# State space chunks in one straight program, ternary weights made beside a projection, and a feed-forward layer fused with its norms

## The diff under test

`mamba_chunk`, `load_chunk` and `masked_decays` go; `ssm` takes their place, one stage for all eight chunks without a loop. Ten iterations each start chunk i, continue chunk i-1 and end chunk i-2. Tiles that live across iterations are doubled, each kind of product has one PSUM bank, and slices are read in place. The mask of the spans is applied to the small gram matrix instead (`cb`). The output goes into `xbc`, the residual sum into `x`.

`ternary_weights` runs the output projection and the quantisation in one stage. `layernorm` gives its last product to GpSimd. `net` replaces the last network, the norm before it, the norm after it, the store and the load: one stage. It reads the accumulator `acc` of the delta rule, so the copy to `x` goes. Its up and gate products have two pairs of banks where they had three.

```diff
 layernorm:
-                        dve.tensor_tensor(x[:, :, v * W:(v + 1) * W], d[:, v % 3, :, :],
-                                          mid(inv[:, :], KT), ALU.mult).then_inc(written, 1)
+            def _(pool):
+                for g in range(G):
+                    pool.wait_ge(inv_ready, g + 1)
+                    pool.tensor_tensor(x[:, :, g * W:(g + 1) * W], d[:, g % 3, :, :],
+                                       mid(inv[:, g % 2, :], KT), ALU.mult).then_inc(written, 1)
+def ternary_weights(nc, k, banks, whole, weights, sources, project, add):
...
+            def _(pe):
+                for s in range(N // W * KT):
+                    if s == 3:
+                        pe.wait_ge(sized, 3)
+                        pe.matmul(banks[4][:, 0:3], k.ones[:, :], size[:, :], start=True, stop=True).then_inc(summed, 1)
+                    if s >= 4:
+                        pe.wait_ge(added, s - 3)
+                    project(pe, s, banks[s % 4]).then_inc(out_ready, 1)
...
+            def _(dve):
+                for s in range(N // W * KT):
+                    if s == 3:
+                        dve.wait_ge(summed, 1)
...
+                    dve.wait_ge(out_ready, s + 1)
+                    add(dve, s, banks[s % 4]).then_inc(added, 1)
+                    for op in range(2 * (s - 3), min(2 * (s - 2), 9)) if s >= 3 else ():
...
+def net(nc, k, banks, src, x, part, weights, loads, scales, out):
+    norms = [("in", 0), ("in", 1), ("in", 2), ("out", 0), ("in", 3), ("out", 1), ("out", 2), ("out", 3)]
...
+                mean("in", 0)
+                variance("in", 0)
+                pe.wait_ge(loaded, 80)
+                pe.wait_ge(zeroed, 1)
+                for g in range(G):
+                    pe.wait_ge(normed, in_x(g))
+                    for f in range(FT):
+                        s = g * FT + f
+                        if s >= 2:
+                            pe.wait_ge(hidden, s - 1)
+                        for i in range(2):
+                            for c in range(KT):
+                                mm = pe.matmul(banks[2 * (s % 2) + i][:, :], weights[i][:, c, f * P:(f + 1) * P],
+                                               x[:, c, cols(g)], start=c == 0, stop=c == KT - 1)
+                        mm.then_inc(products, 1)
+                        if f == 0 and g:
+                            down(g - 1)
+                        if f == 1 and g + 1 < G:
+                            mean("in", g + 1)
+                        if f == 2 and g:
+                            mean("out", g - 1)
+                        if f == 3 and g + 1 < G:
+                            variance("in", g + 1)
+                        if f == 4 and g:
+                            variance("out", g - 1)
+                down(G - 1)
+                mean("out", G - 1)
+                variance("out", G - 1)
...
+def ssm(nc, k, banks, t, x):
+    z_bank, span, gram_bank, x_bank, off_bank, diag_bank, state_bank = banks[0], k.psum[:, 1:3, :], *banks[3:8]
...
+        def _(pool):
...
+            for i in range(NC + 1):
+                for b in range(B):
+                    if i < NC - 1:
+                        pool.wait_ge(xdt_ready, at(i, b) + 1)
...
+                    if 1 <= i < NC:
+                        pool.wait_ge(off_ready, at(j, b) + 1)
...
+                    if i + 1 < NC:
+                        decays(i + 1, b)
+                    if i >= 1:
+                        pool.wait_ge(y_added, at(j, b) + 1)
...
+                        pool.tensor_tensor(y, y, t.xd[:, j % 2, b, :], ALU.add).then_inc(y_summed, 1)
...
+                        pool.wait_ge(z_gated, at(j, b) + 1)
+                        pool.tensor_tensor(y, y, t.sz[:, j % 2, b, :], ALU.mult).then_inc(y_gated, 1)
...
+        def _(pe):
...
+            def gate(i, b):
+                since(pe, z_gated, at(i, b))
...
+            for i in range(NC + 2):
+                new, mid_, old = i < NC, 1 <= i <= NC, i >= 2
+                if new:
+                    grams(i)
+                if mid_:
+                    off(i - 1, 0)
+                if new:
+                    turn_x(i, 0)
+                    spans(i, 0)
+                if mid_:
+                    diag(i - 1, 0)
+                if new:
+                    turn_x(i, 1)
+                if mid_:
+                    off(i - 1, 1)
+                if new:
+                    spans(i, 1)
+                if old:
+                    turn_y(i - 2, 0)
+                if mid_ and i < NC:
+                    state(i - 1, 0)
+                if new:
+                    gate(i, 0)
+                if mid_:
+                    diag(i - 1, 1)
+                if old:
+                    turn_y(i - 2, 1)
+                if mid_ and i < NC:
+                    state(i - 1, 1)
+                if new:
+                    gate(i, 1)
...
+        def _(act):
+            for i in range(NC + 1):
+                if i < NC:
+                    for b in range(B):
+                        act.wait_ge(spans_ready, at(i, b) + 1)
...
+                    for b in range(B):
+                        act.wait_ge(z_ready, at(i, b) + 1)
...
+                if i >= 1:
+                    for b in range(B):
+                        act.wait_ge(y_gated, at(j, b) + 1)
...
+                    act.activation(t.sd[:, 0, :], t.ss[:, :], ACT.Sqrt, scale=1.0 / DI, bias=k.eps5[:, :]).then_inc(std_ready, 1)
...
+        def _(dve):
...
+            for i in range(NC + 2):
...
+                if old:
+                    j = i - 2
+                    dve.wait_ge(std_ready, j + 1)
+                    dve.reciprocal(t.sd[:, 1, :], t.sd[:, 0, :]).then_inc(inv_ready, 1)
...
+                if mid_:
+                    take_diag(i - 1, 0)
...
-            with nc.Fori(0, NC - 1) as i:
-                mamba_chunk(nc, k, banks, t, x, i, i + 1)
-            mamba_chunk(nc, k, banks, t, x, NC - 1, None)
+            ssm(nc, k, banks, t, x)
 delta:
-                dve.tensor_copy(x[:, :, :], t.acc[:, :, :])
```

More of the change, by code:

```diff
@@ L43 @@
 FT = -(-FF // P)
+NET = ([P, KT, FT * P], [P, KT, FT * P], [P, FT, D])
 HK, HV = 16, 32
@@ L206, in ffn @@
+                        dve.reciprocal(inv[:, v % 2, :], std[:, v % 2, :]).then_inc(inv_ready, 1)
+            @block.gpsimd
+            def _(pool):
[3 more added lines that the diff above has]
+                                       mid(inv[:, g % 2, :], KT), ALU.mult).then_inc(written, 1)
+def ffn(nc, k, banks, x, part, weights):
+    G, parts = N // W, 2
     with ExitStack() as ctx:
@@ L207, in ffn @@
         sb = lambda n, s, dt=F32: ctx.enter_context(nc.sbuf_tensor(f"{part}_{n}", s, dt))
[L208 to L217, removed]
@@ L248, in ffn @@
[L248 to L283, removed]
@@ L340, in _ @@
                     src = banks[2 * (s % 3)][:, :]
[L341 to L345, removed]
+                    act.activation(sg[:, s % 3, :], src, ACT.Sigmoid).then_inc(gated, 1)
+                    if s:
                         take_h(s - 1)
-                    if ternary and f == 1 and g + 1 < G:
+                    if f == 1 and g + 1 < G:
                         take_x(g + 1)
-                if ternary:
-                    take_h(G * FT - 1)
+                take_h(G * FT - 1)
             @block.gpsimd
             def _(pool):
-                for s in range(G * FT if ternary else 0):
+                for s in range(G * FT):
                     g, f = divmod(s, FT)
@@ new lines, in ternary_weights, with since, _ @@
+def ternary_weights(nc, k, banks, whole, weights, sources, project, add):
+    def since(eng, sem, n):
+        if n > 0:
+            eng.wait_ge(sem, n)
+    flat = lambda m: m[:, :, :].rearrange("p k f -> p (k f)")
+    full = FF // P * P
+    with ExitStack() as ctx:
+        sb = lambda n, s: ctx.enter_context(nc.sbuf_tensor(f"quant_{n}", s, F32))
+        size, half = sb("size", [P, 3]), sb("half", [P, 2, 3])
+        above, below = sb("above", [P, KT * FT * P]), sb("below", [P, KT * FT * P])
+        with stage(nc, "zeroed", "loaded", "sized", "summed", "halved", "compared", "rounded", "out_ready", "added") as (
+                block, zeroed, loaded, sized, summed, halved, compared, rounded, out_ready, added):
+            @block.sync
+            def _(sp):
+                sp.wait_ge(zeroed, 1)
+                for w, src in zip(whole, sources[0:2]):
+                    sp.dma_start(w[:, :, 0:FF], src.rearrange("(k p) f -> p k f", p=P)).then_inc(loaded, 16)
+                sp.dma_start(whole[2][:, 0:FT - 1, :],
+                             sources[2][0:full, :].rearrange("(k p) f -> p k f", p=P)).then_inc(loaded, 16)
+                sp.dma_start(whole[2][0:FF - full, FT - 1, :], sources[2][full:FF, :]).then_inc(loaded, 16)
+                sp.wait_ge(loaded, 64)
+            @block.scalar
+            def _(act):
+                act.wait_ge(loaded, 64)
+                for i, w in enumerate(whole):
+                    if i:
```

(328 more changed lines are left out.)

343 lines of the change are left out of this document (108 added, 235 removed).

## The program it belongs to

```python
x = _layernorm(x + state_space(x))        # DI = 512 inner features, 8 heads, state 64
x = _layernorm(x + ternary_ffn(x))
x = _layernorm(x + gated_delta(x))
x = _layernorm(x + scaled_ffn(x))

# state_space, per chunk; A = decays, xc = x * dt, z = gate
Y_diag = einsum('bclhn,bcshn,bchls,bcshp->bclhp', Cc, Bc, exp(segsum(A)), xc)
h = dec * h + einsum('bcshn,bchs,bcshp->bchpn', Bc, decay_states, xc)   # prev is h before it
Y = Y_diag + einsum('bclhn,bchpn,bchl->bclhp', Cc, prev, exp(A_cumsum)) + D * xh
yf = Y * silu(z);  return (yf * rsqrt(mean(yf * yf) + EPS) * norm_w) @ out_proj_w.T

# ternary_ffn, w1, w2: 704 x 256, w3: 256 x 704
quantize = lambda w: clip(round(w / (mean(abs(w)) + EPS)), -1, 1)
hidden = sigmoid(x @ quantize(w1).T) * (x @ quantize(w2).T);  return hidden @ quantize(w3).T

# scaled_ffn
return ((silu(x @ gate_w.T * gate_s) * (x @ up_w.T * up_s)) @ down_w.T) * down_s
```

## The kernel as it stood

| what | value |
|---|---|
| median of 3 runs (lowest to highest) | 3081.18 us (3080.58 to 3081.77) |
| the profiled execution's own time | 3080.78 us |
| span of its profile | 3079.0 us |
| busy: PE, DVE, ACT, POOL | 2656.9, 1964.5, 1364.2, 1518.4 us |

### Its profile

The page is one execution under the profiler, slowest core; times in us unless marked ns, Lnnn a source line. Parts: engine busy times, 40 slices in busy tenths (PEclk is TensorE's granted clock), DMA queues, the critical chain, the costliest instruction groups (busy, mean ns, idle before and its releaser), DMA issues. The chain is left out here.

```text
span 3079.0 us, 51602 instructions
## 1 busy us (share of the span) xinstructions
PE 2656.9 (86%) x18582; PEld 1854.0 (60%) x18590; DVE 1964.5 (64%) x3979; ACT 1364.2 (44%) x2571; POOL 1518.4 (49%) x3383
## 2 busy tenths in 40 slices
PE   5677856369999999999999999999999999997597
PEld 2444344247767677676777777777676777676242
DVE  5355454256777777777777777777777777763413
ACT  5233132235545555555455555554555555443111
POOL 0111022065666666656666666666666656663000
PEclk9678978579999999999999999999999999999799
DMA  1011000111111111111111111111112111110000
GB/s 50 24 36 36 0 29 13 38 35 49 46 39 45 39 51 58 59 46 39 46 39 49 52 53 59 39 46 39 49 35 68 49 51 46 39 46 8 28 0 28
DMA packets 113748, 123.03 MB, mean 40 GB/s; under 512 B 75744, under 2 KB 93024, under 8 KB 104800
## 3 DMA queue, kind: packets, MB, share of 16 engines
q1 hardware_dynamic: 113504, 119.83, 12.5%
HBM read 101.20 MB, written 2.88 MB: 34 GB/s over the span
## 5 line engine op out<-in xcount | busy, mean ns | idle before, releaser
L1131 PE MATMUL psum<-x,d_w 128*128 128x512 f32 x1024 | 501.4, 614 | 52.6 <-DVE d_cv L1539 24.9
L1084 POOL TENSOR_TENSOR d_inv<-d_inv,d_prod 128x126 f32<-128x126 f32 (+22 forms) x992 | 364.4, 367 | 77.7
L1080 POOL TENSOR_TENSOR d_prod<-d_inv,d_blk 128x126 f32<-128x126 f32 (+22 forms) x992 | 349.4, 352 | 77.5 <-DVE d_blk L1637 2.3
L1396 ACT ACTIVATE d_Und<-psum,d_sc 128x128 f32<-128x128 f32 x448 | 139.8, 364 | 478.4 <-PE psum L1181 478.4
L1131 PEld LDWEIGHTS psum<-x,d_w 128*128 128x128 f32 x1024 | 187.5, 196 | 208.9 <-issue 153.4
L1140 PE MATMUL psum<-d_wz,x 128*128 128x256 f32 x1024 | 271.2, 387 | 3.7 <-DVE d_V L1568 0.2
L1539 DVE SCALAR_TENSOR_TENSOR d_cv<-psum,d_taps,d_cv 128x1023 f32<-128x1023 f32 (+2 forms) x192 | 243.5, 1268 | 20.3 <-ACT d_cv L1410 19.0
L1583 DVE SCALAR_TENSOR_TENSOR d_rest<-psum,d_mine,d_V 128x128 f32<-128x128 f32 x448 | 135.8, 345 | 174.6 <-PE psum L1240 174.4
L1171 PE MATMUL psum<-d_yq,d_wo 128*128 128x512 f32 x520 | 244.4, 603 | 0.8 <-ACT d_yq L1382 0.8
L1595 DVE SCALAR_TENSOR_TENSOR d_S<-d_S,d_mine,psum 128x128 f32<-128x128 f32 x384 | 115.4, 342 | 177.3 <-PE psum L1195 177.3
L1388 ACT ACTIVATE d_z<-psum 128x256 f32<-128x256 f32 x256 | 98.2, 383 | 267.9 <-PE psum L1140 267.9
(11 more groups left out here) (299 smaller groups left out, 5986.5 us busy)
## 6 DMA issues: line engine op xcount, KB each, us to landing
d_G<-rows SPq DMA_DIRECT2D x32, 1024.0 KB, 5.4
d_qe<-rows SPq DMA_DIRECT2D x32, 1024.0 KB, 4.7
d_w<-in_w_heads SPq DMA_DIRECT2D x17, 512.0 KB, 3.3
d_inv<-seed SPq DMA_DIRECT2D x32, 256.0 KB, 2.6
d_TT<-d_TTc SPq DMA_DIRECT2D x128, 64.0 KB, 2.3
m_bx<-m_xbc SPq DMA_DIRECT2D x16, 256.0 KB, 2.7
d_wz<-in_w_gates SPq DMA_DIRECT2D x16, 256.0 KB, 3.0
d_wo<-in_w_out SPq DMA_DIRECT2D x16, 256.0 KB, 2.6
```

What stands on the lines that cost most here:

```text
L1080: pool.tensor_tensor(prod, T[:, 0:m, j:j + 1].to_broadcast([P, m, w]), mid(A[:, j, j + 1:], m), ALU.mult).then_inc(solve_step, 1)
L1084: pool.tensor_tensor(T[:, 0:m, j + 1:], T[:, 0:m, j + 1:], prod, ALU.add).then_inc(solve_step, 1)
L1131: mm = pe.matmul(wide[:, j * W:(j + 1) * W], t.w[:, kt, w * P:(w + 1) * P], x[:, kt, b * L + j * W:b * L + (j + 1) * W], start=kt == 0, st ...
L1396: ins = act.activation(t.Und[:, c % 2, r * P:(r + 1) * P], banks[3][:, r * P:(r + 1) * P], ACT.Copy, scale=sc(b)[:, 2, c, r:r + 1])
```

## Measured

The kernel now needs 4.0% less time.

The changed kernel takes 2957.81 us, the median of 4 runs (2952.99 to 2961.55), against 3080.88 us before, the median of 4 runs: a ratio of 0.9602, with a 95% interval of 0.9588 to 0.9616. The profiled execution took 2961.55 us with a span of 2959.5 us, 119.5 us shorter than the span before.

A forecast was written before the change was run, and what follows sets the result against it. The prediction took a chain across engines to bound the state space chunks, with TensorE as the floor. Its terms of -38, -20, -5 and -29 us summed to -92, so 2990 us, with a range of 2962 to 3018.

The forecast's parts named there:

- I take about 20 us as its floor and 23 us an iteration: State space chunks: TensorE nearly filled at a better clock, 192 us instead of 230 from 103 us on, -38.
- filling and draining: State space chunks: 8 us on top of the iterations, within the 192 us forecast for the stage.
- GpSimd's share: State space chunks: VectorE loses the chunk copy, a scaling, two y additions and gatings and the state decay to GpSimd.
- The ternary weights: Output projection: load and rounding lie behind the 32 us projection, which stalls some 6 us for the sizes: -20.
- The two layer norms: First and second norm: each passes a 1.2 us product to GpSimd, -5 together.
- The last network: Last accumulation to the end: six of eight norms go between the network's products, 181 us instead of 210, -29.
- The way to the other side: State space chunks: single PSUM buffers and in-order queues make iterations 33 us, +100 against -54 elsewhere, 3127 us; chance of slower 0.02.

## Looking back

### Why the prediction was right in direction and wrong in size

The main cause of the outcome is that three state space chunks in flight fill TensorE. It is busy for all of a 17.55 us iteration at a granted clock of 1.00, where a chunk took 27.8 us with 21.2 us of TensorE at 0.81. With the same straight program run one chunk at a time the kernel took 3046.35 us instead of 2957.81, and a chunk 30.8 us.

- **The step that failed: "I take about 20 us as its floor and 23 us an iteration".** The forecast saw the right limit, TensorE, and took its time too long. It read 21.5 us of busy time per chunk as if the lower clock hardly mattered. Busy time is longer at a lower clock: with the four mask products of a chunk, which the change removes, put back into the changed kernel, an iteration took 18.43 us at 1.00, where about the same products took 21.2 us at 0.81. Without them 17.55 were measured, not 20. The same products of the spans took 5.0 us a chunk before and 3.9 after, the eight output transposes 2.0 and 1.2. On top the forecast put 3 us an iteration, without saying for what; TensorE had no idle time, so nothing came on top. The 10.3 us that an iteration saves are thus 6.6 us of idle TensorE, 2.8 us of busy time at the lower clock, and 0.9 us of mask products. Eight iterations came out 43.6 us shorter than forecast, and filling and draining 6 us longer (14.1 us instead of 8). The term was -75.8 us instead of -38, and that alone is more than the error of the sum.
- **Why the clock rose.** In the kernel before, TensorE waited 4.4 us for the normed output and 2.1 us at the barrier; the products after the waits ran slower, 3.03 us for the first four products of the spans against 2.04 us for the next four. Five products that nothing reads, put into that wait of 4.4 us in each chunk of the kernel before, took 14.4 us off it, and two of its chunks ran at a clock of 1.00. This agrees with the Trainium skill, "TensorE: Matmul & The Clock Gate", "What's actually happening", which says that the engine has two clock levels, 1.2 and 2.4 GHz, and gets the upper one when it has been kept busy. One chunk of the kernel before, and records of TensorE in it and at the start of the next:

```profile
251.78:279.56 27.78, 21.19 (x82) 12.43 (x83) 16.31 (x27) 9.01 (x14) 3.94 (x3) 0.81 0.12 33
```

```profile
254.03 3.03 PE L586 MATMUL psum<-m_gU,after 128*128 128x512 f32 x4
...
275.42 1.97 PE L613 MATMUL psum<-ident,m_yc 128*128 128x128 f32 x8 [4.36 <-DVE m_yc L685]
279.52 1.22 PE L572 MATMUL psum<-m_bx 64*128 64x128 f32 x4 [2.14 <-PEq L66]
```

- **A condition that the forecast took for granted: GpSimd's share.** It counted the moved operations as work off VectorE. With only the skip term and the gate of each chunk back on VectorE one run took 2981.88 us against 2957.81; VectorE was busy 18.7 us an iteration instead of 13.7, and TensorE waited for it and ran at a clock of 0.85 to 0.92.
- **The ternary weights: right, in part by luck.** Forecast -20, by the traces -19.7. The fourth projection product waits for the weight sizes, as forecast, but 3.5 us instead of 6; two things that were not forecast fill the rest: behind the wait that product takes 5.5 us instead of 3.4, and the last rounding ends 1.7 us after the last sum.
- **The two layer norms: too much.** Forecast -5, by the traces -0.8. Handing the last product to GpSimd shortens VectorE's part of a group from 5.7 to 4.3 us, but that product takes 2.34 us on GpSimd instead of 1.22, and its last one stands at the end. In the first norm TensorE's first products, for the means, were slower as well, 6.67 us for eight records against 3.67 before.
- **The last network: right in mechanism, 7 us short.** For the norm ahead of it, the network and the tail the forecast was 16 + 146 + 19 = 181, measured were 17.4 + 152.7 + 17.6 = 187.7. The forecast had the norms between the products at the upper clock and without waits. The first two sets of products took 9.36 us instead of 6.9 after TensorE's wait for the first norm, and two full groups took 39.3 us instead of 30.9 + 6.9: 0.8 us of each is idle TensorE, waiting for a square root and for the normed input.
- **The way to the other side**, iterations of 33 us through single PSUM banks, did not happen: no product of an iteration waited for its bank. The bank of the x transposes, for one, is written at 169.68 us and again at 173.62 us, and VectorE has read it by 171.7 us.

What each piece of the removed overhead (barrier, staged loads, chunk copy) would be worth by itself was not separated; what was measured is that without the overlap a chunk was longer with all of it gone (30.8 us instead of 27.8).

### What to carry to other kernels

Before a floor is taken from TensorE's busy time, multiply it by the granted clock of that stretch. This is a rough estimate: from the loop it gives 21.2 x 0.81 = 17.2 us where about the same products took 18.43 us at a clock of 1.00, from the straight program run one chunk at a time 21.5 x 0.83 = 17.8 us where they took 17.55. A chain that leaves TensorE idle pays for the wait and for the slower products behind it, and both come back when the gap is filled. When pieces of work are overlapped until one engine is full, count every engine's work per iteration, and keep the second busiest below the first with room for the waits that two engines cause each other: here VectorE at 13.7 us left TensorE's 17.55 us full, and at 18.7 us it did not.

### What the runs showed of the hardware

Records of VectorE and GpSimd run long where the two engines overlap. The scaling of the output, 483 ns in the mean before, took between 475 and 2956 ns in one iteration of the kernel after, and GpSimd's addition between 1257 and 2189 ns, while TensorE was busy throughout. The records of that iteration on the timelines of the two engines:

```profile
172.38 3.35 DVE L970 TENSOR_SCALAR m_yc<-m_yc,m_sd 128x512 f32<-128x512 f32 x2
```

```profile
172.16 1.04 POOL L766 TENSOR_TENSOR m_S<-m_S,m_all 64x512 f32<-64x512 f32 x1
173.16 1.89 POOL L751 TENSOR_TENSOR m_gU<-upto,m_all 128x1024 f32<-128x1024 f32 x1
```

The long scaling begins inside GpSimd's first record and ends 0.3 us after its second one. The Trainium skill, "SBUF — State Buffer", "Who interferes with whom", says that the two engines share a pair of ports, which one of them holds as an exclusive lock for a whole instruction. The records fit it: the scaling begins behind a GpSimd record and does not end before it. Here it outlasts two of them; no run changed that alone, so this cause is not shown. In the kernel after the long record costs nothing, since VectorE has 3.8 us to spare in an iteration. With the skip term and the gate back on VectorE there was no such room: the pair of scalings took 3.74 us against 0.88 in the kernel before, and a product of 128x1024 elements 3.35 us against 1.25, and TensorE waited 2.37 us for the sum behind that product.
